# A graph layer and an FFN on one core: the hidden layer's partial sums added without a folding product

**Profile.** The page is one execution under the profiler, slowest core; times in us unless marked ns, Lnnn a source line. Parts: engine busy times, 40 slices in busy tenths (PEclk is TensorE's granted clock), DMA queues, the critical chain, the costliest instruction groups (busy, mean ns, idle before and its releaser), DMA issues. The chain is left out here.

```text
span 1385.5 us, 22485 instructions
## 1 busy us (share of the span) xinstructions
PE 1283.3 (93%) x6707; PEld 1076.2 (78%) x6707; DVE 1138.8 (82%) x2815; ACT 726.7 (52%) x960; POOL 852.5 (62%) x625
## 2 busy tenths in 40 slices
PE   4083899999999999999999999999999999999995
PEld 3062688888888888888888888888888888888884
DVE  8997778888888888888888888888888888888863
ACT  2701365555555555655555555555555555555542
POOL 8895466656665666566556655665666566656542
PEclk9555799999999999999999999999999999999996
DMA  5011122222222212222222232222222222222100
GB/s 189 6 56 42 41 76 78 94 73 91 73 101 76 93 75 98 74 91 75 99 76 88 77 103 74 90 78 96 75 93 74 101 78 90 80 96 85 57 31 32
DMA packets 39996, 110.01 MB, mean 79 GB/s; under 512 B 12462, under 2 KB 13550, under 8 KB 39960
## 3 DMA queue, kind: packets, MB, share of 16 engines
q1 hardware_dynamic: 26056, 89.03, 17.7%
q0 software_dynamic: 13904, 20.55, 4.9%
HBM read 89.47 MB, written 41.00 MB: 94 GB/s over the span
## 5 line engine op out<-in xcount | busy, mean ns | idle before, releaser
L1038 PE MATMUL ps_z<-w_lo,yt_hi 128*128 128x512 f32 x1264 | 510.0, 403 | 0.0
L1038 PE MATMUL ps_z<-w_hi,yt_hi 128*128 128x512 f32 x1264 | 503.1, 398 | 0.8 <-DVE yt_lo L852 0.7
L1038 PE MATMUL ps_z<-w_hi,yt_lo 128*128 128x512 f32 x1264 | 496.1, 393 | 0.0
L387 POOL TENSOR_TENSOR gn_r<-shared,in_tile 128x1024 fp32r<-128x1024 f32 x79 | 190.8, 2415 | 349.2 <-issue 274.6
L1038 PEld LDWEIGHTS ps_z<-w_hi,yt_hi 128*128 128x128 f32 x1264 | 237.8, 188 | 54.8 <-DVE yt_lo L852 1.4
L1038 PEld LDWEIGHTS ps_z<-w_hi,yt_lo 128*128 128x128 f32 x1264 | 238.5, 189 | 46.1
L1038 PEld LDWEIGHTS ps_z<-w_lo,yt_hi 128*128 128x128 f32 x1264 | 238.6, 189 | 41.9
L394 POOL TENSOR_TENSOR xt_r<-shared,xt_r 128x1024 fp32r<-128x1024 f32 x79 | 191.4, 2423 | 111.6 <-ACT shared L555 111.6
L831 DVE TENSOR_TENSOR shared<-ps_z,shared 128x512 f32<-128x512 f32 x158 | 109.3, 692 | 131.8 <-PE ps_z L1038 131.8
L402 POOL TENSOR_TENSOR shared<-shared 128x1024 f32<-128x1024 f32 x79 | 190.6, 2413 | 5.5 <-ACT shared L540 5.5
L546 ACT ACTIVATE shared<-shared,f_bi,f_sc 128x1024 f32<-128x1024 f32 x79 | 98.3, 1245 | 117.1 <-DVE f_bi L792 117.1
(11 more groups left out here) (156 smaller groups left out, 2047.6 us busy)
## 6 DMA issues: line engine op xcount, KB each, us to landing
shared<-in_x SPq DMA_DIRECT2D x78, 512.0 KB, 3.3
out<-shared SPq DMA_DIRECT2D x78, 512.0 KB, 2.6
shared<-in_L_gnn_W SPq DMA_DIRECT2D x8, 512.0 KB, 3.3
shared<-in_x,idx_src POOLq DMA_INDIRECT x79, 4.3
g_dinv<-dinv_dram,idx_dinv POOLq DMA_INDIRECT x79, 3.1
shared<-in_L_ffn_U SPq DMA_DIRECT2D x1, 1024.0 KB, 5.7
shared<-in_L_ffn_V SPq DMA_DIRECT2D x1, 1024.0 KB, 7.3
shared<-in_L_gnn_b SPq DMA_DIRECT2D x1, 512.0 KB, 6.7
```

The source lines that it names most:

```text
L387: pool.tensor_tensor(gn_r[:, :], gn_t, gn_hi_t.bitcast(F32), ALU.subtract).then_inc(gn_lo, 1)
L1038: mm = pe.matmul(ps_z[:, h * H2:(h + 1) * H2], y_part, w_part, start=(k == 0 and part == 0), stop=last)
```

**Starting point.**

| what | value |
|---|---|
| time, median of 3 (range) | 1387.94 us (1387.36 to 1388.12) |
| profiled execution, span | 1385.5 us |
| TensorE busy, share of the span | 1283.3 us (93%) |
| VectorE busy | 1138.8 us (82%) |
| ScalarE busy | 726.7 us (52%) |
| GpSimd busy | 852.5 us (62%) |
| TensorE, VectorE busy in the 200 us from 600 | 200.00 us, 167.19 us, granted clock 1.00 |
| ScalarE copies out of PSUM, mean of one: L562, 128x128; L554, 128x1024 | 266 ns; 1017 ns |
| TensorE L1076, the folding product | 158 matmul records, two per tile, median 275 ns of one |

**Reference program.**

```python
def reference(x, src, dst, gnn_W, gnn_b, U1, V1, b1, U2, V2, b2):     # x: 10000 x 1024, rank 256, hidden 64
    x = x + gnn(layernorm(x), edge_index, gnn_W, gnn_b)
    x = x + ffn(layernorm(x)[None], U1, V1, b1, U2, V2, b2)[0]
    return x

def gnn(x, edge_index, W, b):
    ...
    norm = dinv[src] * dinv[dst]
    h = x @ W
    msg = h[src] * norm[:, None]
    out = segment_sum(msg, dst, num_segments=n) + b
    return relu(out)

def ffn(x, U1, V1, b1, U2, V2, b2):
    P = einsum('bsd,dr->bsr', x, U1)
    H = gelu(einsum('bsr,rf->bsf', P, V1) + b1)      # the tanh form
    Q = einsum('bsf,fr->bsr', H, U2)
    return einsum('bsr,rd->bsd', Q, V2) + b2
```

**Patch.** The folding product, its matrix and its semaphore go. ScalarE now copies the upper 64 partitions of all 256 columns of the first layer's output to the lower partitions in SBUF; VectorE adds the lower partitions of the output to them (256 columns), and then the two column halves of that sum (128 columns, both inputs in SBUF), with a wait on its own first addition in between. The sum stands in 64 partitions instead of 128, and gelu reads it from SBUF. The copies and the subtraction that make h_a and h_b read 64 partitions. TensorE runs products 12 to 36 of the tile in one stretch.

```diff
--- before.py
+++ after.py
@@ -114,12 +114,13 @@
         uv2_a = sb("uv2_a", [P, D], F32R)
         uv2_b = sb("uv2_b", [P, D], F32R)
         b1_t = sb("b1_t", [P, 1], F32)
-        h_sum = sb("h_sum", [P, P], F32)
-        h_t = sb("h_t", [P, P], F32)
+        h_two = sb("h_two", [P, 2 * P], F32)
+        h_lo, h_half = h_two[0:FF, :], h_two[FF:P, :]
+        h_one_t = sb("h_one_t", [P, P], F32)
+        h_t, h_sum = h_one_t[0:FF, :], h_one_t[FF:P, :]
         h_a = sb("h_a", [P, P], F32R)
         h_b = sb("h_b", [P, P], F32R)
         ident = sb("ident", [P, P], F32)
-        fold = sb("fold", [P, P], F32)
         below = sb("below", [P, P], F16)
         iota_t = sb("iota_t", [P, NT], F32)
         iota_t16 = sb("iota_t16", [P, NT], F16)
@@ -199,8 +200,7 @@
         over_ready = sem("over_ready")
         tables_ready, dinv_ready = sem("tables_ready"), sem("dinv_ready")
         dinv_out = sem("dinv_out")
-        fold_ready = sem("fold_ready")
-        xT_lo, h_parts, h_summed, h_folded = sem("xT_lo"), sem("h_parts"), sem("h_summed"), sem("h_folded")
+        xT_lo, h_parts, h_halves, h_summed = sem("xT_lo"), sem("h_parts"), sem("h_halves"), sem("h_summed")
         g_zero, g_rest_zero = sem("g_zero"), sem("g_rest_zero")
         h_one = sem("h_one")
         gn_hi, gn_lo, h_gelu, h_hi = sem("gn_hi"), sem("gn_lo"), sem("h_gelu"), sem("h_hi")
@@ -308,11 +308,6 @@
                                pattern=[[-1, P]], channel_multiplier=1).then_inc(ident_ready, 1)
             pool.affine_select(out=below[:, :], in_=below[:, :], compare_op=ALU.is_ge, fill=1.0, base=0,
                                pattern=[[-1, P]], channel_multiplier=1).then_inc(ident_ready, 1)
-            pool.memset(fold[:, :], 0.0).then_inc(fold_ready, 1)
-            for i, base in enumerate((0, FF, -FF)):
-                pool.wait_ge(fold_ready, i + 1)
-                pool.affine_select(out=fold[:, :], in_=fold[:, :], compare_op=ALU.not_equal, fill=1.0, base=base,
-                                   pattern=[[-1, P]], channel_multiplier=1).then_inc(fold_ready, 1)
             for table, base in ((iota_t, 0), (iota_t16, 0), (iota_self, int(BIG)), (iota_1, 1), (iota_16, 1)):
                 pool.iota(table[:, :], [[1, table.shape[1]]], base=base, channel_multiplier=0,
                           allow_small_or_imprecise_dtypes=True).then_inc(consts, 1)
@@ -558,22 +553,22 @@
 
                 t = number(m, j)
                 act.wait_ge(h_ps, t + 1)
-                wait(act, h_folded, t)
-                act.copy(h_sum[:, :], ps_q[:, 0:P]).then_inc(h_parts, 1)
+                wait(act, h_summed, t)
+                act.copy(h_lo[:, :], ps_q[FF:P, 0:2 * P]).then_inc(h_parts, 1)
 
             def hidden(m, j):
                 t = number(m, j)
-                act.wait_ge(h_folded, t + 1)
+                act.wait_ge(h_summed, t + 1)
                 wait(act, h_ready, t * 2)
-                act.activation(h_t[:, :], ps_q[:, H2:H2 + P], ACT.Gelu_apprx_tanh, bias=b1_t[:, :],
+                act.activation(h_t[:, :], h_sum[:, :], ACT.Gelu_apprx_tanh, bias=b1_t[FF:P, :],
                                scale=1.0).then_inc(h_gelu, 1)
 
             def hidden_high(m, j):
                 t = number(m, j)
                 act.wait_ge(h_gelu, t + 1)
                 wait(act, q_ps, t)
-                act.copy(h_a[:, :], h_t[:, :]).then_inc(h_hi, 1)
-                act.copy(h_b[0:FF, :], h_t[0:FF, :]).then_inc(h_ready, 1)
+                act.copy(h_a[0:FF, :], h_t[:, :]).then_inc(h_hi, 1)
+                act.copy(h_b[0:FF, :], h_t[:, :]).then_inc(h_ready, 1)
 
             def step(m, j):
                 order = [(-2, hidden_parts), (1, high_part), (-2, hidden), (-2, hidden_high), (-1, normalise), (2, high_rows),
@@ -811,12 +806,15 @@
 
                 t = number(m, j)
                 dve.wait_ge(h_parts, t + 1)
-                dve.tensor_tensor(h_sum[:, :], ps_q[:, P:2 * P], h_sum[:, :], ALU.add).then_inc(h_summed, 1)
+                wait(dve, h_gelu, t)
+                dve.tensor_tensor(h_half[:, :], ps_q[0:FF, 0:2 * P], h_lo[:, :], ALU.add).then_inc(h_halves, 1)
+                dve.wait_ge(h_halves, t + 1)
+                dve.tensor_tensor(h_sum[:, :], h_half[:, 0:P], h_half[:, P:2 * P], ALU.add).then_inc(h_summed, 1)
 
             def hidden_low(m, j):
                 t = number(m, j)
                 dve.wait_ge(h_hi, t + 1)
-                dve.tensor_tensor(h_a[FF:P, :], h_t[FF:P, :], h_a[FF:P, :].bitcast(F32),
+                dve.tensor_tensor(h_a[FF:P, :], h_t[:, :], h_a[0:FF, :].bitcast(F32),
                                   ALU.subtract).then_inc(h_ready, 1)
 
             def add_bias(m, j):
@@ -1000,7 +998,6 @@
             mm.then_inc(digits_ps, 1)
             pe.wait_ge(w_hi_ready, KC)
             pe.wait_ge(w_lo_ready, KC)
-            pe.wait_ge(fold_ready, 4)
 
             def neighbours(m, j):
                 t = number(m, j)
@@ -1068,12 +1065,6 @@
                 for k in range(KC):
                     mm = pe.matmul(ps_q[:, 0:2 * P], uv1[:, k], xt_r[:, k], start=(k == 0), stop=(k == KC - 1))
                 mm.then_inc(h_ps, 1)
-
-            def ffn_fold(m, j):
-
-                t = number(m, j)
-                pe.wait_ge(h_summed, t + 1)
-                pe.matmul(ps_q[:, H2:H2 + P], fold[:, :], h_sum[:, :], start=True, stop=True).then_inc(h_folded, 1)
 
             def ffn_out(m, j):
                 t = number(m, j)
@@ -1099,11 +1090,7 @@
                     if exists(*after):
                         turn_y(*after)
                     if exists(*now):
-                        product(*now, CUTS[0], CUTS[1])
-                    if exists(*past):
-                        ffn_fold(*past)
-                    if exists(*now):
-                        product(*now, CUTS[1], CUTS[2])
+                        product(*now, CUTS[0], CUTS[2])
                     if exists(*past):
                         ffn_out(*past)
                     if exists(*now):
```

**Forecast.** TensorE was taken as the bound; of 0.23 us saved per tile, a 0.2 us stall left 0.03 to 0.1 us, 2 to 8 us on 79 tiles. Expected: 1383 us, between 1370 and 1395.

**Outcome.** The edit cost 0.59% of the run time.

| | before | after |
|---|---|---|
| time, median (range) | 1387.65 us (1385.09 to 1388.12) | 1395.32 us (1394.25 to 1396.96) |
| profiled execution, span | 1385.5 us | 1392.6 us |
| one tile, mean from 600 to 960 us | 15.37 us | 15.46 us |
| VectorE busy | 1138.8 us (82%) | 1178.6 us (85%) |

The ratio is 1.0059 with a 95% interval of 1.0046 to 1.0073: clearly slower, though by well under 1%, and just outside the predicted range. The granted clock is 1.00 in the steady part of both traces, so it has no part in the difference. The extra 0.09 us of a tile is 7 us on 79 tiles, which is the difference of the two profiled spans, so it arises in the steady part.

The account below looks back on a forecast made before the run.

Parts of the forecast that it names:

- The bound before: Steady part: TensorE bounds, its slices at nine tenths or more, one tile every 15.36 us.
- the fold at 0.23 us: Folding product on TensorE: costs about 0.23 us of a tile, 18 us over 79 tiles if nothing else bound.
- The turn of the bound: After the change: TensorE's bound turns into a ring through VectorE and the second FFN layer; TensorE stalls 0.2 us a tile.
- slack of 0.38 us at the load of h_a: Between L819's end at 708.47 and TensorE's load of h_a at 708.90: 0.43 us, less about 0.05 handover.
- a ring through VectorE: Through VectorE and the second FFN layer, the new bound; 15.48 us long if VectorE is delayed by 0.5 us.
- VectorE's delay: VectorE's next statistics (L778) and the gapless chain from there to L819 start some 0.35 us later.
- first addition starts later: VectorE's first addition: the wider ScalarE copy ahead of it starts it some 0.1 us later.
- from there to the next statistics, more than before: VectorE's pair of additions: 0.46 us more, partly absorbed by the 0.14 us GpSimd wait and 0.08 us overlap; 0.25 us foretold.
- The middle term: VectorE's stretch from the first addition to the next statistics: 0.25 us more than before.
- 0.08 us of overlap: On VectorE before the next statistics (L778): about 0.08 us of overlap comes back, reducing the delay.
- the prediction's own sum: At h_a: delay 0.35 plus TensorE's earlier arrival 0.23 take 0.58 us out of 0.38, a 0.2 us stall per tile.
- this side: Slower ending: additions and wait delay VectorE by 0.5 us, ring 15.48 us, time about 1397 us; chance 0.26.

**Why the prediction was wrong.**

**Where the change took effect.** The prediction forecast 1383 us, a gain of about 5 us, from 1370 to 1395; the kernel took 1395.32 us, 0.59% more than before (interval 0.46% to 0.73%). The main cause: the added work on VectorE makes h_a and yt_lo (the low part of the transposed y) ready 0.52 us later in each tile, and two loads of TensorE that used to find them ready now wait. A ring is closed, from TensorE's x transposes over the first FFN layer, ScalarE's copy and VectorE's chain to yt_lo and back to the x transposes, which may overwrite the PSUM tile only when yt_lo has been read out of it. Before, this ring took 14.94 us (yt_lo ready at 14.84 us after the transposes, and 0.10 us of handover), hidden under a tile of 15.37 us; with 0.52 us more it takes 15.46 us, and that is the tile after the change. TensorE's own work without the fold takes 15.07 us. So 0.39 us of stall stands against 0.30 us saved. Two runs show both sides: with the folding product alone left out the kernel took 1364.26 us (ratio 0.9834), and with a product of the same size put back into the changed kernel it took 1394.80 us (ratio 1.0052, against 1.0059 without it), as if it were free.

**The bound before was named rightly, its proof was weak.** The prediction took TensorE as the bound from its busy share. That busy time is 200.00 of 200 us before and 199.87 of 200 us after, where the ring is the bound, so it does not tell the two apart. What tells them apart is that no load of TensorE waited in the steady part before, and that the removal alone paid. The prediction sized the fold at 0.23 us from the distance of the products around it, 18 us in all; the run with only the removal gave 22 to 23 us, 0.30 us a tile. The missing 0.06 us lies in the other products: without the fold between them those between the two FFN layers follow each other at 0.2271 us on average instead of 0.2295, and there are 24. Why was not tried.

**The turn of the bound was named rightly, the ring only in part.** The prediction said that slack of 0.38 us at the load of h_a would be used up and that TensorE's bound would turn into a ring through VectorE. The trace shows that: TensorE waited at h_a in 39 of 39 tiles. But a second ring, over yt_lo and the x transposes, is at least as long as the one over the second FFN layer, and it alone keeps the tile where it is when the wait at h_a is taken away, as shown below.

**The step that failed is the size of VectorE's delay: 0.35 us foretold, 0.52 us measured.** A delay of 0.35 us would have made the ring 15.29 us, shorter than the tile before, and the kernel faster; 0.52 us made it longer. The ring had room for 15.37 - 14.94 = 0.43 us. The delay consists of small terms, averaged over the tiles from 600 to 960 us:

| term | foretold | measured |
|---|---|---|
| first addition starts later | 0.10 us | 0.17 us |
| from there to the next statistics, more than before | 0.25 us | 0.28 us |
| small operations behind that stretch | 0 | 0.07 us |
| h_a ready later | 0.35 us | 0.52 us |

The durations were foretold well: the copy of 256 columns took 370 ns (266 ns for 128, 0.10 us more), the addition of 256 columns 418 ns (0.42 us foretold), the second addition 302 ns (0.29 us foretold). The second addition is no cheaper with 64 partitions than the old one with 128 (292 ns); the other two came out where the sizes with 128 partitions had put them. What was missed is that ScalarE's copy itself also started 0.05 us later after the transposes, that VectorE followed it 0.02 us later than before, and that the shifted chain fell into GpSimd's issue of an indirect DMA: an operation on three columns took 245 ns instead of 169 (groups from 600 to 1200 us, the change and then the kernel before).

```profile
L783 DVE TENSOR_SCALAR ln_v<-ln_mv 128x3 f32<-128x3 f32 x39 | 9.6, 245 | 1.3
...
L788 DVE TENSOR_SCALAR ln_v<-ln_mv 128x3 f32<-128x3 f32 x39 | 6.6, 169 | 1.4
```

The middle term came near by luck. The prediction let 0.08 us of overlap come back behind the second addition, and none did: from the first addition to the next statistics 0.78 us passed where its numbers give 0.67. But it had read the 0.43 us for the same stretch before from a tile with the shortest wait for GpSimd, and the mean is 0.50; the two errors nearly cancel. With the measured sizes the prediction's own sum has the right sign: 0.52 + 0.30 - 0.38 = 0.44 us of stall against 0.30 us saved (measured 0.39). The prediction had priced this side, at a delay of 0.5 us, with 1397 us, and gave it 26 in 100.

**One wait was overlooked, and it was the nearer one.** Only the load of h_a was checked, 0.42 us behind h_a on average. The same chain also makes yt_lo, for which the x transposes wait, because both use one PSUM tile. Before, their load came 0.30 us after yt_lo and their first product 0.53 us after it (0.65 us for h_a); after, the product comes 0.10 us behind yt_lo and 0.06 us behind h_a. With the second FFN layer two products later, the wait for h_a vanished and the kernel still took 1393.43 us (ratio 1.0042): the wait had moved to yt_lo. So the wait at h_a, the only one the prediction named, does not set the time by itself. With the transposes moved two products later too, the ratio stayed at 1.0043: the product of the neighbours' rows now waited for gn_r, which the same chain feeds, 12.4 us in 600 us, and VectorE's small operations stretched more. Moving one reader uncovered the next; taking time out of the chain helped. Without the second addition (the sum of the column halves left out) the kernel took 1377.72 us (ratio 0.9927), and with GpSimd's DMA issue moved out of the way as well 1368.91 us (ratio 0.9861).

**What to carry to other kernels.**

When work goes from a full engine to one with idle time, the idle share (here 16% of VectorE in the steady part) does not tell what it will cost. List every result that the receiving engine makes behind the new work in its fixed order, with the slack to the product that reads it, and take the smallest slack, less the handover. A delay beyond that slack makes the kernel slower, whatever the full engine saves; a delay between the slack less the saving and the slack gives back only a part of the saving; only a smaller one lets it pay in full. Here the smallest slack was 0.53 us at yt_lo, 0.43 us without the handover, and the delay 0.35 us foretold and 0.52 us measured. That close, a tenth of a microsecond in a tile of 15 decides the sign, so the handovers and the short waits count as much as the operations, and they are better averaged over many tiles than read from one. The removal alone, even with a wrong sum, is the cheapest run to find out what it is worth, before anything is put in its place.

**What the runs showed of the hardware that was not expected.**

An operation of VectorE on three columns can take 0.41 us instead of 0.17 us beside GpSimd's issue of an indirect DMA, which takes 1.00 us. In the run without the second addition, issues started at 700.64 and 716.05 us and the operations that started 0.56 us (701.20) and 0.59 us (716.64) behind them ended at 701.61 and 717.02 us, 0.97 us behind the issue's start. In the kernel before, the same two kinds of operation started 0.30 and 0.51 us behind it (705.53 and 705.74 us, the issue at 705.23 us) and took 0.17 us each. The eight traces, from 300 us on, bear this out: of these operations, 268 started 0.54 to 0.76 us behind the start of the issue and lasted until 0.96 to 0.98 us behind it, one more at 0.54 us did not stretch, and none did that started earlier. Only these operations, with one tensor input and constants, stretched; 205 operations with two tensor inputs (`scalar_tensor_tensor`, one or three columns) started 0.54 to 0.80 us behind it, and none of them took over 0.23 us. Moving the issue by about 0.7 us against VectorE's chain brought both back to 170 ns and gave 9 us of time.

The Trainium skill, SBUF — State Buffer, section "Who interferes with whom", says that VectorE and GpSimd share a port pair as an exclusive lock, that `tensor_scalar` operations can take it in a two-port mode, and that whoever issues first has it for the whole instruction while the other blocks. The trace agrees in the direction in which GpSimd was first: the small operations end with the issue. It does not agree with the whole instruction, if the profile's 1.00 us are the instruction: operations that started up to 0.53 us into the issue kept their 0.17 us. That a lock is taken only in the last 0.4 us or so of the issue is what the rows here suggest; that it is this lock was not isolated.

A folding product of 128x128 in a stream of 128x512 products, which stand 0.23 us apart, cost 0.30 us in all, more than one of those four times as wide: 0.23 us at its place and the rest spread over its neighbours. It is a product of plain fp32 operands and left two matmul records and two weight loads ("x2" in the line), where the others left one of each.

```profile
705.00 0.38 PE L1076 MATMUL ps_q<-h_sum,fold 128*128 128x128 f32 x2
```
